# Layer 0's attention of an eight-core transformer kernel: one load queue, tokens copied before rounding, products on whole weights

**Profile.** One profiled execution on the slowest core, in us unless ns is written; L12 is line 12 of the kernel. 1 busy time (PEld: TensorE's weight loads), 2 busy tenths in 40 slices (PEclk: granted clock), 3 DMA queues, 4 the chain that ended last, 5 costly groups with the idle time before them and its releaser, 6 DMA issues. The chain is left out here.

```text
span 334.6 us, 7040 instructions; the slowest of 8 cores (332.9 to 334.6 us)
## 1 busy us (share of the span) xinstructions
PE 301.5 (90%) x2407; PEld 243.4 (73%) x2423; DVE 238.0 (71%) x539; ACT 180.0 (54%) x437; POOL 177.7 (53%) x186
## 2 busy tenths in 40 slices
PE   7587799999999997988999999889989899899994
PEld 3356699998589864856899999547665566499993
DVE  4556677776477879675768874575778767579995
ACT  3257667775275557834576664134442356275640
POOL 1069933255136579933053797679724750106881
PEclk9799899999999999999999999999999999999999
DMA  7576820528200049006815200580000000172000
GB/s 159 210 230 180 215 69 2 167 118 248 44 1 2 1 106 319 18 1 190 266 52 217 66 1 2 164 262 2 2 1 2 0 2 2 58 228 96 0 2 31
DMA packets 12524, 31.25 MB, mean 93 GB/s; under 512 B 4165, under 2 KB 8009, under 8 KB 10570
## 3 DMA queue, kind: packets, MB, share of 16 engines
q1 hardware_dynamic: 11770, 29.17, 29.2%
q0 software_dynamic: 288, 1.44, 1.7%
q10 hardware_dynamic: 432, 0.20, 0.2%
HBM read 30.54 MB, written 0.26 MB: 92 GB/s over the span
## 5 line engine op out<-in xcount | busy, mean ns | idle before, releaser
L129 DVE TENSOR_TENSOR moe_wl<-moe_raw,moe_wh 128x768 fp32r<-128x768 f32 x35 | 34.9, 999 | 3.6 <-ACT moe_wh L121 3.6
L121 ACT CAST moe_wh<-moe_raw 128x768 fp32r<-128x768 f32 x45 | 37.2, 833 | 0.0
L1575 ACT ACTIVATE L_pT<-L_psE 128x1024 f32<-128x1024 f32 x20 | 20.5, 1024 | 25.4 <-PE L_psE L1539 25.4
L3199 POOL TENSOR_TENSOR L1moe_hl<-L1moe_hf,L1moe_hh 128x256 fp32r<-128x256 f32 x22 | 20.1, 923 | 25.2 <-ACT L1moe_hh L3239 22.5
L1554 DVE TENSOR_REDUCE L_mxp<-L_psS 128x8 f32<-128x1024 f32 (+2 forms) x24 | 24.7, 1042 | 7.7 <-PE L_psS L1525 7.5
L547 POOL TENSOR_TENSOR moe_wl<-moe_raw,moe_wh 128x1024 fp32r<-128x1024 f32 x9 | 22.5, 2502 | 14.0 <-ACT moe_wh L537 13.4
L129 POOL TENSOR_TENSOR moe_wl<-moe_raw,moe_wh 128x768 fp32r<-128x768 f32 x12 | 22.1, 1842 | 2.5 <-DVE L3moe_hl L2484 2.2
L537 POOL CAST moe_wh<-moe_raw 128x1024 fp32r<-128x1024 f32 x9 | 9.7, 1090 | 20.7 <-PE l_psY L727 20.7
L737 DVE TENSOR_REDUCE l_ss<-l_sq 128x4 f32<-128x512 f32 x16 | 10.4, 681 | 13.5 <-ACT l_sq L779 13.5
L3038 PE MATMUL L1moe_psGU<-L1in_xh,moe_wh 128*128 128x256 f32 x88 | 18.1, 287 | 0.8 <-issue 0.6
L3038 PE MATMUL L1moe_psGU<-L1in_xh,moe_wl 128*128 128x256 f32 x88 | 17.6, 281 | 0.0
(11 more groups left out here) (506 smaller groups left out, 1049.8 us busy)
## 6 DMA issues: line engine op xcount, KB each, us to landing
moe_raw<-in_L_pack SPq DMA_DIRECT2D x14, 1152.0 KB, 9.3
moe_raw<-in_L_attn SPq DMA_DIRECT2D x11, 512.0 KB, 7.1
moe_raw<-in_L_pack SPq DMA_DIRECT2D x2, 768.0 KB, 5.5
L1moe_spread<-in_c_gate_spread POOLq DMA_DIRECT2D x1, 1152.0 KB, 11.2
moe_raw<-in_L_attn SPq DMA_DIRECT2D x2, 256.0 KB, 6.3
moe_raw<-in_L_pack SPq DMA_DIRECT2D x1, 384.0 KB, 4.4
x<-in_x SPq DMA_DIRECT2D x1, 256.0 KB, 3.2
w_L1q<-in_L_xattn_Wq SPq DMA_DIRECT2D x1, 256.0 KB
```

What stands on the lines that cost most here:

```text
L121: copy(self.c.wh[:, s], self.c.raw[:, s]).then_inc(self.s_hi, 1)
L129: ops.tensor_tensor(self.c.wl[:, s], self.c.raw[:, s], self.c.wh[:, s].bitcast(F32), ALU.subtract).then_inc(self.s_lo, 1)
L1575: nc.scalar.activation(pT[m % 2][:], psE[:], ACT.Exp, scale=SCALE).then_inc(s_ex, 1)
L3199: nc.gpsimd.tensor_tensor(hl[u % SETS][:], hf[u % HF][:], hh[u % SETS][:].bitcast(F32), ALU.subtract).then_inc(s_hl, 1)
```

**Timings so far.**

| | us |
|---|---|
| median of 3 runs | 335.31 |
| lowest and highest | 335.05, 337.47 |
| the profiled execution's own time | 336.4 |
| its span on the slowest core (core 6) | 334.6 |
| shortest and longest span of a core | 332.9, 334.6 |
| busy: PE, PE weight loads, VectorE | 301.5, 243.4, 238.0 |
| busy: ScalarE, GpSimd | 180.0, 177.7 |

**Reference program.**

```python
x = x + L0_xattn(layernorm(x), ctx)     # x: 16 x 128 x 256, ctx: 16 x 128 x 128

def L0_xattn(h, ctx, Wq, Wk, Wv, Wo, gq, gk):
    q = (h   @ Wq).reshape(B, Sq, 16, 128)      # Wq 256 x 2048
    k = (ctx @ Wk).reshape(B, Skv, 16, 128)     # Wk, Wv 128 x 2048
    v = (ctx @ Wv).reshape(B, Skv, 16, 128)
    q, k = rmsnorm(q, gq), rmsnorm(k, gk)
    attn = softmax(einsum("bhqd,bhkd->bhqk", q, k) / sqrt(128))
    return einsum("bhqk,bhkd->bqhd", attn, v).reshape(B, Sq, 2048) @ Wo   # Wo 2048 x 256
```

**Modification.**

- All loads of the start go on SyncE's queue, in this order: tokens, group 0's keys and values (one load of 512 KB), identity, both context tiles, group 0's queries, group 1's keys and values, the two gains.
- The tokens' transposes are copied by ScalarE to a float32 tile beside the context; VectorE then makes high and low of all three 128-column tiles at once (`dve_X`). The context's own two operations (`dve_C`) go.
- The first key products wait for the cast and subtraction of all of group 0's key and value weights, and the halves (`act_W0`, `dve_W0`) go.
- The order of the first steps changes on three engines: PE makes the first values ahead of the queries and has 10 matmuls on zeros instead of 2 after the transposes; ScalarE casts group 1's keys ahead of the first norm and copies the first values earlier; VectorE subtracts group 0's queries ahead of the first sum.

```diff
--- before.py
+++ after.py
@@ -460,7 +460,7 @@
     PW = 2 * W
     with ExitStack() as st:
         norm = GroupNorm(c, "l0a", st)
-        cf = [c.sb(f"l0_cf{p}", [P, P], F32, st) for p in range(B)]
+        xf = [c.sb(f"l0_xf{p}", [P, KC + 1, P], F32, st) for p in range(B)]
         xh = [c.sb(f"l0_xh{p}", [P, KC + 1, P], F32R, st) for p in range(B)]
         xl = [c.sb(f"l0_xl{p}", [P, KC + 1, P], F32R, st) for p in range(B)]
         sq = c.sb("l0_sq", [P, 2 * HG, P], F32, st)
@@ -497,10 +497,7 @@
             return psY[:].rearrange("p (h n) -> p h n", h=HG) if half else psP[:]
         S = lambda n: c.sem("l0_" + n)
         s_ctx, s_g = [S(f"ctx{p}") for p in range(B)], S("gqk")
-        s_xt = S("x_transposed")
-        s_ch, s_cl = S("context_high"), S("context_low")
-        s_k0 = S("first_key_weights_loaded")
-        s_k0h, s_k0l = S("first_key_weights_high"), S("first_key_weights_low")
+        s_xt, s_xT = S("x_transposed"), S("xT_copied")
         s_qk = [S("q_made"), S("k_made")]
         s_v, s_vc = S("v_made"), S("v_copied")
@@ -558,39 +555,18 @@
                 high_W(pool, nc.gpsimd.tensor_copy, g, part)
             low_W(pool, nc.gpsimd, g, part)
-        def first_keys(i):
-
-            a = columns(0, KV).start + i * W
-            return slice(a, a + W)
-
-        def act_W0(act, i):
-
-            act.wait_ge((s_k0, s_raw[0][KV])[i], 16)
-            a = first_keys(i)
-            nc.scalar.copy(c.wh[:, a], c.raw[:, a]).then_inc((s_k0h, s_wh[KV])[i], 1)
-
-        def dve_W0(dve, i):
-
-            dve.wait_ge((s_k0h, s_wh[KV])[i], 1)
-            a = first_keys(i)
-            nc.vector.tensor_tensor(c.wl[:, a], c.raw[:, a], c.wh[:, a].bitcast(F32), ALU.subtract).then_inc((s_k0l, s_wl[KV])[i], 1)
-
         def pe_W(pe, g, part):
             pe.wait_ge(s_wh[part], g + 1)
             pe.wait_ge(s_wl[part], g + 1)
-        def dve_C(dve, b):
-
+        def dve_X(dve, b):
+
+            wait(dve, s_xT, b + 1)
             wait(dve, s_ctx[b], 16)
-            nc.vector.tensor_copy(xh[b][:, KC, :], cf[b][:]).then_inc(s_ch, 1)
-            wait(dve, s_ch, b + 1)
-            nc.vector.tensor_tensor(xl[b][:, KC, :], cf[b][:], xh[b][:, KC, :].bitcast(F32), ALU.subtract).then_inc(s_cl, 1)
-
-        def dve_X(dve, b):
-
+            nc.vector.tensor_copy(xh[b][:], xf[b][:]).then_inc(s_xh, 1)
             wait(dve, s_xh, b + 1)
-            nc.vector.tensor_tensor(xl[b][:, 0:KC, :], psX[b][:, 0:KC, :], xh[b][:, 0:KC, :].bitcast(F32), ALU.subtract).then_inc(s_xl, 1)
+            nc.vector.tensor_tensor(xl[b][:], xf[b][:], xh[b][:].bitcast(F32), ALU.subtract).then_inc(s_xl, 1)
         def dve_OL(dve, n):
@@ -608,7 +584,7 @@
         def act_A(act, b):
             wait(act, s_xt, b + 1)
-            nc.scalar.copy(xh[b][:, 0:KC, :], psX[b][:, 0:KC, :]).then_inc(s_xh, 1)
+            nc.scalar.copy(xf[b][:, 0:KC, :], psX[b][:, 0:KC, :]).then_inc(s_xT, 1)
         def w_columns(g, part, i):
@@ -622,13 +598,11 @@
         def pe_FK(pe, n):
             g, b = divmod(n, B)
-            wait(pe, s_cl, b + 1)
+            wait(pe, s_xh, b + 1)
+            wait(pe, s_xl, b + 1)
             x, ww = (xh[b], xl[b]), (c.wh, c.wl)
             wait(pe, s_qn[1], before(n))
-            if n == 0:
-                pe.wait_ge(s_k0h, 1)
-                pe.wait_ge(s_k0l, 1)
-            elif b == 0:
+            if b == 0:
                 pe_W(pe, g, KV)
             for m, (i, j) in enumerate(PASSES):
                 last = nc.tensor.matmul(made(n, 1), x[i][:, KC, :], ww[j][:, w_columns(g, KV, 0)],
@@ -640,7 +614,6 @@
             g, b = divmod(n, B)
             x, ww = (xh[b], xl[b]), (c.wh, c.wl)
             wait(pe, s_qn[0], before(n))
-            wait(pe, s_xl, B if n == 1 else b + 1)
             if b == 0:
                 pe_W(pe, g, Q)
             parts = [(k, i, j) for k in range(KC) for i, j in PASSES]
@@ -655,8 +628,6 @@
             x, ww = (xh[b], xl[b]), (c.wh, c.wl)
             wait(pe, s_ol, n - 3)
             wait(pe, s_vc, n)
-            if n == 0:
-                pe_W(pe, 0, KV)
             for m, (i, j) in enumerate(PASSES):
                 last = nc.tensor.matmul(psV[:], x[i][:, KC, :], ww[j][:, w_columns(g, KV, 1)],
                                         start=m == 0, stop=m == 2)
@@ -681,6 +652,9 @@
             wait(pe, s_kT, n + 1)
             wait(pe, s_e, n)
+            if n == 0:
+
+                wait(pe, s_xT, B)
             for h in range(HG):
                 last = nc.tensor.matmul(psS[:, h, :], qT[:, n % 2, h, :], kT[:, n % 2, h, :], start=True, stop=True)
             last.then_inc(s_s, 1)
@@ -833,16 +807,15 @@
                         sp.wait_ge(s_wl[part], g - 1)
                     at = (g * 3 + part) * PW
                     sp.dma_start(c.raw[:, columns(g, part)], c.dram["L0_attn"][:, at:at + PW]).then_inc(s_raw[g][part], 16)
-                (sem, dst, src), *gains = (first for first in c.first if first[0] is not c.s_identity)
-                sp.dma_start(dst, src).then_inc(sem, 16)
-                for i in range(2):
-                    at = KV * PW + i * W
-                    sp.dma_start(c.raw[:, first_keys(i)], c.dram["L0_attn"][:, at:at + W]).then_inc((s_k0, s_raw[0][KV])[i], 16)
-                    if i == 0:
+                for n, (sem, dst, src) in enumerate(c.first):
+                    if n == 1:
+                        load_w(0, KV)
+                    sp.dma_start(dst, src).then_inc(sem, 16)
+                    if n == 1:
+                        for b in range(B):
+                            sp.dma_start(xf[b][:, KC, :], c.dram["ctxT"][b]).then_inc(s_ctx[b], 16)
                         load_w(0, Q)
-                load_w(1, KV)
-                for sem, dst, src in gains:
-                    sp.dma_start(dst, src).then_inc(sem, 16)
+                        load_w(1, KV)
                 for g, part in ((1, Q), (0, O), (2, KV), (2, Q), (1, O), (3, KV), (3, Q), (2, O)):
                     load_w(g, part)
@@ -871,14 +844,14 @@
                 for b in range(B):
                     pe_A(pe, b)
                 spare = psS[:].rearrange("p h n -> p (h n)")
-                c.pe_keep_clock(psY[:], 2)
+                c.pe_keep_clock(psY[:], 10)
                 pe_FK(pe, 0)
                 pe_FK(pe, 1)
-                wait(pe, s_xl, B)
+                pe_FV(pe, 0)
+                wait(pe, s_xT, B)
                 c.pe_keep_clock(spare, 6)
                 pe_FQ(pe, 0)
                 pe_FQ(pe, 1)
-                pe_FV(pe, 0)
                 pe_FV(pe, 1)
                 pe_FK(pe, 2)
                 c.pe_keep_clock(spare, 2)
@@ -934,14 +907,11 @@
                 norm.dve_stats(dve, 0)
                 for b in range(B):
                     norm.dve_apply(dve, 0, b, s_xt)
-                for b in range(B):
-                    dve_C(dve, b)
-                dve_W0(dve, 0)
+                dve_W(dve, 0, KV)
                 for b in range(B):
                     dve_X(dve, b)
+                dve_W(dve, 0, Q)
                 dve_F1(dve, 0, 1)
-                dve_W(dve, 0, Q)
-                dve_W0(dve, 1)
                 dve.wait_ge(c.s_first, c.n_first)
                 nc.vector.scalar_tensor_tensor(c.gqk[:], c.g0[:, 0:1], SCALE, c.g0[:, 1:2], ALU.mult, ALU.mult).then_inc(s_g, 1)
                 dve_F2(dve, 0, 1)
@@ -1005,26 +975,20 @@
             @block.scalar
             def _(act):
-                for sem, dst, src in c.first:
-                    if sem is c.s_identity:
-                        act.dma_start(dst, src).then_inc(sem, 16)
-                for b in range(B):
-                    act.dma_start(cf[b][:], c.dram["ctxT"][b]).then_inc(s_ctx[b], 16)
                 nc.scalar.preload_act_table_set("natural_log_exp_and_others")
-                act_W0(act, 0)
+                act_W(act, 0, KV)
                 for b in range(B):
                     act_A(act, b)
+                act_W(act, 0, Q)
                 act_F(act, 0, 1)
-                act_W(act, 0, Q)
+                act_W(act, 1, KV)
                 act.wait_ge(s_nothing, 3)
                 act_R(act, 0, 1)
-                act_W0(act, 1)
                 act_F(act, 0, 0)
-                act_W(act, 1, KV)
+                act_V(act, 0)
                 act_R(act, 0, 0)
                 act_F(act, 1, 1)
                 act_F(act, 1, 0)
-                act_V(act, 0)
                 act_V(act, 1)
                 act.wait_ge(s_g, 1)
                 act_FT(act, 0)
```

**Forecast.** The prediction took PE's waits in the first 24 us of layer 0 as the limit. Terms of 2.4 + 1 + 1.5 made about 5 us, nearly 4.4 counted as kept, giving 331.0 us, range 327.5 to 336.0.

**Outcome.** Change in run time: -1.1%.

The changed kernel took 332.06 us (median of 4 runs, 331.57 to 332.55) against 335.91 us for the kernel before on the same chip. The ratio is 0.9886, with a 95% interval of 0.9854 to 0.9918, so about 3.8 us were gained. The profiled execution's own time was 332.47 us; its cores' spans run from 328.1 to 330.7 us with a median of 329.4, where the kernel before had 333.55.

What follows compares the result with a forecast made beforehand.

Steps and rivals of the forecast that it cites:

- PE is limited by what it waits for, and an earlier start is kept: First 24 us of layer 0: waits, not work, limit PE; nearly 4.4 of about 5 us earlier start is kept.
- The wait for the second context tile goes, and the first key product starts 2.4 us earlier, near 9.5 us: Layer 0's start: VectorE's 3.16 us wait ends with context landing near 7 us; first key product 2.4 us earlier.
- the weights should land near 6 us: Loads on SyncE's queue: 512 KB of key and value weights land near 6 us at 200 to 300 GB/s.
- The work behind the landing: Before the first key product: cast 1.04 us, subtraction about 1.2, copy and subtraction over three tiles about 0.95.
- The ten fillers keep the clock, worth 1 us: PE before the first key product: ten fillers bridge the wait, avoiding the 0.57 clock between 12 and 16 us; 1 us.
- The new order of ScalarE's list is worth 1.5 us (forecast as 1 to 2): ScalarE: group 1's key cast before the first norm, values' copy before the second; transposes another 1 to 2 us earlier.
- The sum: At the transposes: 2.4 + 1 + 1.5, about 5 us earlier.
- The way to the other side, a slower kernel: Start loads: identity and context land at 9 us, clock falls, queries near 18 us; 337.5 us; slower by over 1%: 0.11.

**Why the prediction was right in its number and wrong in its split.**

The prediction was 331.0 us, faster by over 1% as the likeliest case; measured were 332.06 us and a ratio of 0.9886. The main cause of the measured outcome is the single load queue. Put on the kernel before by itself (identity and both context tiles moved from ScalarE's queue to SyncE's, behind the first half of the key weights) it gave a ratio of 0.9909, 3.1 us of the 3.8, while the new order of steps by itself gave none (1.0021), and with ten filler matmuls 0.9980, not resolved from none. In the changed kernel the queue is not enough, though: with ScalarE's order of steps put back there, 3.2 of the 3.8 us were lost.

*PE is limited by what it waits for, and an earlier start is kept.* Right. The first transposes of queries and keys start 3.9 us earlier (22.63 to 18.74, medians of the cores), layer 0's attention ends 4.2 us earlier, the median core's span is 4.2 us shorter. The prediction expected nearly 4.4 of its 5 us to be kept; of the 3.9 nothing was lost.

*The wait for the second context tile goes, and the first key product starts 2.4 us earlier, near 9.5 us.* The wait was read rightly: it stood on all eight cores, 1.5 to 3.2 us each, and is gone. But the step that failed is what the prediction let follow it, "the weights should land near 6 us". In the changed kernel the cast of the whole 512 KB starts at 7.1 us on the median core (8.8 on the slowest), VectorE's subtraction at 8.2 and its first copy of tokens at 9.3. The term that was mis-sized is this landing. In part it was the rate: 200 to 300 GB/s had been assumed, and between 4 and 6 us the cores got 153 to 241 GB/s, six of the eight less than 180. The rest is open: on core 6 238 GB/s between 2 and 4 us and 153 between 4 and 6 make 0.78 MB, about what tokens and weights hold (768 KB), and still the cast began only at 7.38. The work behind the landing was sized well: on core 6 it took 3.27 us (7.38 to 10.65), against about 3.2 in the forecast. So the first key product came at 10.37 on the median core, 0.8 us earlier than before and not 2.4. With the half weights and the context's own operations kept, the one queue brought it to 8.51, 2.6 us earlier; the changed kernel's wait for whole weights, with tokens and context rounded together behind them, takes 1.9 us of that back.

*The ten fillers keep the clock, worth 1 us.* The clock was 1.00 between 12 and 16 us on all eight cores, where it had been 0.57 to 0.73, as said, and it was worth a little more: from the first key product to the first query product 4.2 us became 3.5, with 0.7 us of value passes added in between, so 1.4 us less for the same work. But the fillers are not what kept it on most cores. With 2 fillers put back in the changed kernel the clock still stood at 1.00 on six of eight cores; it fell on two (0.67 and 0.58), so that the latest core lost 1.5 us at the transposes where the median lost 0.3. The ratio was 0.9917, 1.0 us more at the point estimate, but the intervals overlap. Where PE waits longer, on the kernel before with the new order, ten fillers instead of two left the low clock of that stretch on one core instead of six.

*The new order of ScalarE's list is worth 1.5 us (forecast as 1 to 2).* Right in size at the median. In the kernel before PE stood 1.40 us ahead of the second values, on every core, because ScalarE copied the first ones late:

```profile
21.34 0.50 PE L661 MATMUL l_psV<-moe_wh,l_xh 128*128 128x512 f32 x1 [1.40 <-ACT l_v L785]
```

In the changed kernel this wait is gone on all eight cores. From the first query product to the transposes 7.3 us became 4.9, of which 0.7 us are value passes that only moved to ahead of the query product; 1.7 us are left. Undone in the changed kernel, ScalarE's two moves cost more than that: the transposes came 2.9 us later and the time rose by 3.2 us.

*The sum.* At the median core the three terms measured 0.8, 1.4 and 1.7 us, 3.9 in all, where 2.4, 1 and 1.5 had been forecast. The start was taken 1.6 us too large and the two others 0.6 too small together, so that the total came out closer than its largest term; that much is luck.

*The parts do not add in the time.* Undone one at a time from the changed kernel, order, queue and fillers are worth 3.2, 2.4 and 1.0 us, 6.6 in all against 3.8 measured; added one at a time to the kernel before, the queue is worth 3.1, the order nothing, the order with ten fillers 0.7 within noise. On the median core the added parts nearly do: there the queue alone gives 2.3 us and the order with ten fillers 2.2, against about 4 for the whole change. The difference is the slowest core. With the new order and ten fillers but two queues, eight of ten runs had one or two cores with a mean clock under 0.990 and a span of 334.4 to 335.4 us, and they set the time; the two runs without took 333.89 and 334.06 us, nearly as little as the 333.5 of the queue alone. Such cores were 0 of 32 in the four runs of the changed kernel and 4 of 32 in the four with the queue alone, against 30 of 88 before. So order and fillers together were not worthless without the queue; their gain was hidden behind one late core.

*The way to the other side, a slower kernel*, one queue delivering in order behind 768 KB, did occur in part: on the slowest core of the profiled execution the identity landed only at 9.5 us and the weights at 8.8. The clock held through it at 1.00, the query products started at 15.58 and not near 18, and the transposes at 20.43, ahead of the earliest core before (22.01).

Why the small loads suffer on their own queue: the Trainium skill, "DMA: Bandwidth & Descriptors", section "Queues, rings and completion order", says that each DMA engine takes turns between the queues it has work for, a packet at a time. This agrees with the landings: the second context tile, 64 KB, needed 8.8 us from its issue on core 6, and the weights suffer too, with the first half's cast at 6.30 us on two queues and 5.11 on one (medians), and the whole weights' at 8.48 and 7.10. No row here shows the turns themselves.

Open is whether whole weights and joint rounding help or hurt with everything else in place: one queue, half weights and the new order together were not run. Nor was the number of queues separated from the place in the queue: no run had the small loads on the one queue but behind the queries' weights. The changed kernel and the one queue alone differ by 0.2%, and their intervals overlap.

**What to carry to other kernels.**

At a start where everything waits for loads, try the small tensors that the first product needs on the same queue as the large ones, just behind the first piece and ahead of the next large one: here moving 192 KB was worth 3.1 of 336.9 us. When two late items meet at one step, the gain of mending either depends on the other, so price a part by doing it alone as well as by undoing it alone. And when the time is that of the slowest of eight cores, read the latest core beside the median, over all runs: here the new order alone brought the median core's transposes 1.3 us earlier for no gain in the time, and with ten fillers 2.2 us of the median span were hidden by one core at a lower clock. When a term of a forecast is read as the distance between two events, look whether a piece of work has moved across one of them.

**What the runs showed of the hardware.**

One VectorE operation of 128x1 elements, the product of the two gains, took 2.23 us instead of 0.15 when a GpSimd subtraction that had started first ran beside it: in the kernel before with the new order and ten fillers it started at 15.20 and ended at 17.43, GpSimd's at 15.05 and 17.41. It did so on all eight cores of that run, and each time it ended within 0.03 us of GpSimd's end. The Trainium skill, "SBUF — State Buffer", section "SBUF: two separate sides", describes an exclusive lock between the two engines, held for a whole instruction, when a VectorE operation with two inputs in SBUF meets a GpSimd operation that reads SBUF; the rows agree, with a wait to the other's end and not a slower rate. VectorE's scaling for the first norm stands behind it, but here it did not set the transposes: VectorE's next sum then waited 3.61 us for ScalarE. It appeared only in kernels where ScalarE casts group 1's keys early and GpSimd's work starts earlier with them.

Landing times of the same load differ much between cores of one execution: in the changed kernel the first transposes of tokens, which wait for the tokens and the identity matrix, started at 7.06 us on one core and at 9.53 on another.
